# Products of the graph convolution made before the degrees are known, scaled in place, and x loaded a second time

## The diff under test

The weights of the convolution are loaded in the first block, and the 49 products are made there, each copied unscaled from PSUM to the place of the same window in X. In the second block, once `dis` is known, VectorE scales four groups of seven windows in X and ScalarE the other three, window by window; SyncE stores each group from X to the table, waits for all stores, and issues the load of x into X again, without waiting for it. Who adds to X in the third block waits for that second load, group by group. The windows' samples are counted five at a time instead of ten, the step that splits the keys stands behind the scaling on VectorE, and the ten loads of the attention's weights are issued by ScalarE behind its first two batches of one-hot matrices instead of by SyncE at the block's start.

```diff
-        for g in range(SLOTS // 10):
-            w0 = g * 10
-            for w in range(w0, w0 + 10):
+        each = t["per_count"]
+        for g in range(SLOTS // each):
+            w0 = g * each
+            for w in range(w0, w0 + each):
                 link(dve.tensor_scalar(t["junk"], t["bc"][:, :], t["ids"][:, w:w + 1], 0.0,
                                        ALU.is_lt, ALU.add, accum_out=row_f[:, w:w + 1]))
-            s = slice(w0, w0 + 10)
+            s = slice(w0, w0 + each)
             link(dve.tensor_scalar(row_f[:, s], row_f[:, s], t["low"][0], t["low"][1], ALU.add, ALU.max))
             link(dve.tensor_copy(row_i[:, s], row_f[:, s]))
             dve.sem_inc(t["rows_known"], 1)
...
-            if w % 10 == 0:
-                pool.wait_ge(t["rows_known"], w // 10 + 1)
+            if w % t["per_count"] == 0:
+                pool.wait_ge(t["rows_known"], w // t["per_count"] + 1)
...
-                  load_signal=64, ids=spot_id, low=(-1.0, 0.0), keys=gnn_keys, per_signal=10)
+                  load_signal=64, ids=spot_id, low=(-1.0, 0.0), keys=gnn_keys, per_signal=10, per_count=5)
...
-        def x_landed(eng, signals, g):
-            eng.wait_ge(signals[g], x_signal(g))
+        def x_landed(eng, signals, g, times=1):
+            eng.wait_ge(signals[g], times * x_signal(g))
...
                 load_x(sp, s_in)
+                for c in range(2):
+                    sp.dma_start(gw[:, c, :], gnn_w[c * P:(c + 1) * P, :]).then_inc(gw_in, 16)
                 swap_sync(sp, te)
...
-                for w in range(W + 1):
+                for w in range(W + 3):
                     if w < W:
                         if w >= 2:
                             act.wait_ge(turned, w - 1)
                         act.activation(xn[:, w % 2, :], X[:, w, :], ACT.Identity,
                                        bias=shift[:, w:w + 1], scale=rinv[:, w:w + 1]).then_inc(normed, 1)
-                    if w:
+                    if 0 < w <= W:
                         act.wait_ge(turned, w)
                         act.activation(XT[:, :, (w - 1) * P:w * P], tp[(w - 1) % 2][:, :, :], ACT.Copy).then_inc(moved, 1)
+                    if w >= 3:
+                        act.wait_ge(h_mm, w - 2)
+                        act.activation(X[:, w - 3, :], hp[(w - 3) % 2][:, :], ACT.Copy).then_inc(h_kept, 1)
 
             @block.tensor
             def _(pe):
                 pe.wait_ge(c_in, 16)
-                for w in range(W):
-                    pe.wait_ge(normed, w + 1)
+                pe.wait_ge(gw_in, 32)
+                for w in range(W + 2):
                     if w >= 2:
                         pe.wait_ge(moved, w - 1)
-                    for c in range(2):
-                        mm = pe.transpose(tp[w % 2][:, c, :], xn[:, w % 2, c * P:(c + 1) * P], ident)
-                    mm.then_inc(turned, 1)
+                    if w < W:
+                        pe.wait_ge(normed, w + 1)
+                        for c in range(2):
+                            mm = pe.transpose(tp[w % 2][:, c, :], xn[:, w % 2, c * P:(c + 1) * P], ident)
+                        mm.then_inc(turned, 1)
+                    if w >= 2:
+                        v = w - 2
+                        if v >= 2:
+                            pe.wait_ge(h_kept, v - 1)
+                        for c in range(2):
+                            mm = pe.matmul(hp[v % 2][:, :], XT[:, c, v * P:(v + 1) * P], gw[:, c, :], start=(c == 0), stop=(c == 1))
+                        mm.then_inc(h_mm, 1)
...
-        gw = Mx
-        hb = [sb(f"hb{i}", [P, GROUP, D]) for i in range(2)]
-        hp = [pb(f"hp{i}", [P, D]) for i in range(2)]
+        pass_ps = pb("pass_ps", [P, D])
...
-        gw_in, h_mm, h_ok, step2 = sems("gw_loaded", "h_product", "h_scaled", "degree_step")
-        h_out = [sem(f"h_stored{i}") for i in range(2)]
-        LISTS_AFTER = 32
+        place_in, h_even, h_odd, h_out, step2 = sems("place_loaded", "h_even_scaled", "h_odd_scaled", "h_stored", "degree_step")
...
-                sp.dma_start(place[:, :], places).then_inc(gw_in, 16)
-                for c in range(2):
-                    sp.dma_start(gw[:, c, :], gnn_w[c * P:(c + 1) * P, :]).then_inc(gw_in, 16)
+                sp.dma_start(place[:, :], places).then_inc(place_in, 16)
...
+                tv = tab_gnn.rearrange("(p w) d -> p w d", w=W)
+                for g in range(W // GROUP):
+                    sp.wait_ge(h_odd if g % 2 else h_even, g // 2 * GROUP + GROUP if g % 2 else g // 2 + 1)
+                    sp.dma_start(tv[:, g * GROUP:(g + 1) * GROUP, :], X[:, g * GROUP:(g + 1) * GROUP, :]).then_inc(h_out, 16)
+                sp.wait_ge(h_out, 16 * (W // GROUP))
+                load_x(sp, s_in)
...
                      dve.tensor_scalar(tile_copy[:, :], tile_ps[:, :, 0], float(COPY_ROWS), None, ALU.mult))
                 lists_rows(dve, link, te)
                 dis_vector(dve, link)
-                lists_split(dve, link, te)
-                lists_place(dve, link, te, idx_i[:, :], spot[:, :])
+                for g in range(0, W // GROUP, 2):
+                    gs = slice(g * GROUP, (g + 1) * GROUP)
+                    dve.tensor_tensor(X[:, gs, :], X[:, gs, :], dis[:, gs].unsqueeze(2).to_broadcast([P, GROUP, D]),
+                                      ALU.mult).then_inc(h_even, 1)
...
                 link(dve.tensor_copy(passes_i[:, :], passes_f[:, 0:1]))
+                lists_split(dve, link, te)
+                lists_place(dve, link, te, idx_i[:, :], spot[:, :])
...
-                pe.wait_ge(gw_in, 48)
+                pe.wait_ge(place_in, 16)
...
-                for w in range(W):
-                    if w == LISTS_AFTER:
-                        lists_tensor(pe, te)
-                    if w >= 2:
-                        pe.wait_ge(h_ok, w - 1)
-                    for c in range(2):
-                        mm = pe.matmul(hp[w % 2][:, :], XT[:, c, w * P:(w + 1) * P], gw[:, c, :], start=(c == 0), stop=(c == 1))
-                    mm.then_inc(h_mm, 1)
+                lists_tensor(pe, te)
...
                 act.wait_ge(dis_ok, 1)
-                tv = tab_gnn.rearrange("(p w) d -> p w d", w=W)
-                for w in range(W):
-                    g, b = w // GROUP, w // GROUP % 2
-                    if w % GROUP == 0 and g >= 2:
-                        act.wait_ge(h_out[b], 16 * (g // 2))
-                    act.wait_ge(h_mm, w + 1)
-                    act.activation(hb[b][:, w % GROUP, :], hp[w % 2][:, :], ACT.Copy, scale=dis[:, w:w + 1]).then_inc(h_ok, 1)
-                    if w % GROUP == GROUP - 1:
-                        act.wait_ge(h_ok, w + 1)
-                        act.dma_start(tv[:, g * GROUP:(g + 1) * GROUP, :], hb[b][:, :, :]).then_inc(h_out[b], 16)
-                for b in range(2):
-                    act.wait_ge(h_out[b], 16 * ((W // GROUP + 1 - b) // 2))
+                for g in range(1, W // GROUP, 2):
+                    for w in range(g * GROUP, (g + 1) * GROUP):
+                        act.activation(X[:, w, :], X[:, w, :], ACT.Copy, scale=dis[:, w:w + 1]).then_inc(h_odd, 1)
...
                     w = sums[0]
+                    if w % GROUP == 0:
+                        x_landed(dve, s_in, w // GROUP, 2)
                     dve.wait_ge(summed, (w + 1) * TPW)
                     dve.scalar_tensor_tensor(X[:, w, :], ps[w % 3], dis[:, w:w + 1], X[:, w, :],
                                              ALU.mult, ALU.add).then_inc(added, 1)
...
             def _(sp):
-                for c in range(2):
-                    sp.dma_start(wkv[:, c, 0:D], wk_t[c * P:(c + 1) * P, :]).then_inc(w_in, 16)
-                    sp.dma_start(wkv[:, c, D:2 * D], wv_t[c * P:(c + 1) * P, :]).then_inc(w_in, 16)
-                    sp.dma_start(wq_sb[:, c, :], wq[c * P:(c + 1) * P, :]).then_inc(w_in, 16)
-                    sp.dma_start(wo_sb[:, c, :], wo_t[c * P:(c + 1) * P, :]).then_inc(w_in, 16)
-                sp.dma_start(gkv, lnkv[0:1, :].to_broadcast([P, 2 * D])).then_inc(w_in, 16)
-                sp.dma_start(bkv, lnkv[1:2, :].to_broadcast([P, 2 * D])).then_inc(w_in, 16)
                 sort_sync(sp, ta, load_gat)
                 swap_sync(sp, ta)
                 lists_sync(sp, ta, 2)
...
                 onehots(0)
                 onehots(1)
+                for c in range(2):
+                    act.dma_start(wkv[:, c, 0:D], wk_t[c * P:(c + 1) * P, :]).then_inc(w_in, 16)
+                    act.dma_start(wkv[:, c, D:2 * D], wv_t[c * P:(c + 1) * P, :]).then_inc(w_in, 16)
+                    act.dma_start(wq_sb[:, c, :], wq[c * P:(c + 1) * P, :]).then_inc(w_in, 16)
+                    act.dma_start(wo_sb[:, c, :], wo_t[c * P:(c + 1) * P, :]).then_inc(w_in, 16)
+                act.dma_start(gkv, lnkv[0:1, :].to_broadcast([P, 2 * D])).then_inc(w_in, 16)
+                act.dma_start(bkv, lnkv[1:2, :].to_broadcast([P, 2 * D])).then_inc(w_in, 16)
```

(10 more changed lines are left out.)

## The computation

```python
def _L0_gnn_ref(x, W, edge_index):
    N = x.shape[0]
    src, dst = (edge_index[0], edge_index[1])
    h = x @ W
    deg = jax.ops.segment_sum(jnp.ones_like(dst, dtype=h.dtype), dst, num_segments=N)
    deg_inv_sqrt = jnp.where(deg > 0, jax.lax.rsqrt(jnp.maximum(deg, 1)), 0.0)
    norm = deg_inv_sqrt[src] * deg_inv_sqrt[dst]
    msgs = h[src] * norm[:, None]
    return jax.ops.segment_sum(msgs, dst, num_segments=N)
...
xn = _layernorm(x, axis=-1)
x = x + _L0_gnn_ref(xn, L0_gnn_W, edge_index) + _L0_mix_ref(xn[None], ...)[0]
x = x + _L0_ffn_ref(_layernorm(x, axis=-1)[None], ...)[0]
```

## The kernel as it stood

| what | value |
|---|---|
| median of 3 runs | 2767.77 us (2765.93 to 2769.09) |
| the profiled execution's own time | 2763.04 us |
| its span in the profile | 2761.2 us |
| TensorE busy | 1706.5 us (62%) |
| VectorE busy | 1337.2 us (48%) |
| ScalarE busy | 1011.0 us (37%) |
| GpSimd busy | 1769.3 us (64%) |
| HBM read, written | 176.72 MB, 61.79 MB |

### Its profile

How to read it: one execution, slowest core, us unless ns; L and a number is a source line. 1 busy time by engine, 2 the same in 40 slices (tenths; PEclk the granted TensorE clock), 3 DMA queues, 4 the chain that set the end, 5 groups by cost and what they waited for, 6 DMA issues and landing times. The chain is left out here.

```text
span 2761.2 us, 25285 instructions
## 1 busy us (share of the span) xinstructions
PE 1706.5 (62%) x6320; PEld 1271.7 (46%) x6320; DVE 1337.2 (48%) x3324; ACT 1011.0 (37%) x2386; POOL 1769.3 (64%) x1810
## 2 busy tenths in 40 slices
PE   0400078877777760277777767887788887787008
PEld 0200065555444440145554456766666666676006
DVE  8998715665899778512310022333333333333356
ACT  7700044454333330134454322444434444434106
POOL 1000617777777777777777777777777777777730
PEclk9999999999655575579986679999999999999559
DMA  4002333333333485433333311111111111111408
GB/s 109 0 8 71 120 134 102 102 102 102 114 98 105 128 274 179 107 104 101 98 105 105 105 39 43 27 42 42 42 42 42 27 42 42 42 42 41 163 5 321
DMA packets 104065, 242.70 MB, mean 88 GB/s; under 512 B 34305, under 2 KB 53547, under 8 KB 100912
## 3 DMA queue, kind: packets, MB, share of 16 engines
q0 software_dynamic: 72464, 135.26, 19.1%
q1 hardware_dynamic: 30512, 100.10, 10.0%
q10 hardware_dynamic: 1008, 6.42, 0.6%
HBM read 176.72 MB, written 61.79 MB: 86 GB/s over the span
## 5 line engine op out<-in xcount | busy, mean ns | idle before, releaser
L1423 POOL DMA_INDIRECT a_rows<-tab_gat,a_stage x760 | 727.1, 957 | 236.7 <-issue 231.3
L1216 POOL DMA_INDIRECT row_buf<-tab_gnn,tile_lists x557 | 555.0, 996 | 210.8 <-issue 189.8
L1395 PE MATMUL sum_ps<-row_buf,Dr 128*128 128x256 f32 x1114 | 424.9, 515 | 292.3 <-DMA row_buf<-tab_gnn,tile_lists 291.5
L1614 PE MATMUL yp<-room 128*128 128x256 f32 x1568 | 410.3, 424 | 180.9 <-ACT room L1637 180.9
L1395 PEld LDWEIGHTS sum_ps<-row_buf,Dr 128*128 128x128 f32 x1114 | 249.8, 248 | 441.6 <-DMA row_buf<-tab_gnn,tile_lists 265.8
L1614 PEld LDWEIGHTS yp<-room 128*128 128x128 f32 x1568 | 333.5, 216 | 252.6 <-ACT room L1637 188.0
L1254 ACT ACTIVATE Dr<-cst,tile_lists 128x128 f32<-128x128 f32 x833 | 254.4, 387 | 515.0 <-PE sum_ps L1395 510.3
L1604 PE MATMUL hid<-XT,room 128*128 (+2 forms) x1600 | 352.5, 376 | 11.9 <-PEq L1060 11.9
L1216 POOL DMA_INDIRECT room<-tab_gnn,tile_lists x276 | 275.5, 998 | 84.1 <-issue 73.1
L1604 PEld LDWEIGHTS hid<-XT,room 128*128 128x128 f32 x1600 | 301.0, 191 | 51.6 <-issue 12.0
L1449 DVE TENSOR_TENSOR a_e<-a_rows,kept 128x20 f32<-128x20 f32 x152 | 29.3, 193 | 524.3 <-DMA a_rows<-tab_gat,a_stage 518.1
(11 more groups left out here) (323 smaller groups left out, 2156.3 us busy)
## 6 DMA issues: line engine op xcount, KB each, us to landing
y_rest<-y_sb SPq DMA_DIRECT2D x24, 1024.0 KB, 4.0
XT<-y_rest SPq DMA_DIRECT2D x34, 512.0 KB, 13.2
src_rowsa<-room SPq DMA_DIRECT2D x32, 512.0 KB
a_rows<-tab_gat,a_stage POOLq DMA_INDIRECT x760, 2.3
row_buf<-tab_gnn,tile_lists POOLq DMA_INDIRECT x557, 2.8
room<-y_rest SPq DMA_DIRECT2D x14, 512.0 KB, 15.5
tab_gnn<-hb ACTq DMA_DIRECT2D x7, 896.0 KB, 3.6
X<-in_x SPq DMA_DIRECT2D x7, 784.0 KB, 17.2
```

The source lines that it names most:

```text
L1216: pool.indirect_dma_start(rows[t % ROWS], None, tab_gnn, row_index(idx_i, t)).then_inc(landed[t % ROWS // 2], 16)
L1395: pe.matmul(ps[w % 3], Dr[:, t % (2 * BATCH_D), :], rows[t % ROWS], start=(j == 0), stop=(j == TPW - 1)).then_inc(summed, 1)
L1423: pool.indirect_dma_start(rows[:, q, r, :], None, tab_gat, row_index(stage[:, q, :], r)).then_inc(landed[q], 16)
L1614: mm = pe.matmul(yp[e_][:, v, :], hh[:, e_, k, v * P:(v + 1) * P], w2_sb[:, e_, k, :], start=(k == 0), stop=(k == FT - 1))
```

## Expected

GpSimd was taken to bound the kernel from the first gather on. That gather was to come 22 us earlier, near 383 instead of 405.09 us, less 2 us for the reload and late weights: 2748 us, range 2738 to 2758.

## On the chip

Run time stayed within half a per cent, down by 0.43%.

| | before | after |
|---|---|---|
| median | 2769.09 us (5 runs, 2765.93 to 2769.87) | 2756.74 us (5 runs, 2753.62 to 2759.43) |
| ratio, with its 95% interval | | 0.9957 [0.9946, 0.9967] |
| the profiled execution's span | 2761.2 us | 2754.9 us |

The change takes about 12 us off, 0.43%, where 20 were forecast. (The profiled execution of the kernel before, 2763.04 us, was itself 6 us under its median, so the two spans lie closer than the medians.)

A forecast was written before the change was run, and what follows sets the result against it.

The forecast's parts named there:

- GpSimd bounds the kernel from the first gather on: From the first gather: GpSimd's waits for the sums never exceed 0.3 us, so an earlier first gather ends the kernel equally earlier.
- The convolution's products and their copies into X are free under the first sort: Before the degrees are known: the 49 products and their copies move under the first sort, which VectorE sets.
- Counting the windows' samples five at a time instead of ten: At the search's start: five counts of 751 ns fewer ahead, 3.8 us earlier, so the norm is known near 351.5.
- Stores of the scaled table from 353.7: Between norm and gathers: seven stores land between 369 and 379, the reload's issue takes 7.2 us, first gather near 383.
- 2 us off for the reload beside the gathers and the weights behind it: At the first gathers: the reload runs beside some 15 us of them, attention's weights behind it; 2 us of gain lost.
- The strongest way to be slower: First gathers: GpSimd stands for the reload's 25 us, late weights push the second sort 5 past slack; 2775 us, slower 0.04.

## Review

### Why the forecast held, and which term of it was far too small

The main cause of the measured outcome: the first gather of the table starts 24.3 us earlier, and the second load of x takes about 15 of them back. With that load left out (the output then lacks the residual x) the kernel took 2739.5 us (ratio to before 0.9901), with it 2756.7 (0.9957): 15.5 us, good to some 5 us by the intervals of the two ratios. In the traces GpSimd's waits for the sums grew by 15.4 us.

The forecast was 22 us won at the first gather, less 2 for the reload: 2748 us, range 2738 to 2758. That 2756.7 lies inside the range is partly luck. With both terms at their measured size the same sum gives, from the 2767.8 us of the kernel before, 2767.8 - 24.3 + 15.5 = 2759.0 us, just outside; the five runs, from 2753.6 to 2759.4 us, scatter by more than that.

- **GpSimd bounds the kernel from the first gather on, so an earlier gather is an earlier end: right.** It carried through to the last gather from the table, 8.5 us earlier in the trace, which is the 24.3 won less the 15.4 us of added waits within 0.4. Without the reload the first gather came 25.4 us earlier than before and the kernel ended 26.2 us earlier.
- **The convolution's products and their copies into X are free under the first sort: right.** The last copy starts at 157.3 us; the sort ends near 264, as before.
- **Counting the windows' samples five at a time instead of ten starts the search 3.8 us earlier, so that the norm (the inverse root of the degrees) is known near 351.5 us: right.** The search started 4.1 us earlier (273.66 against 277.78), and the norm was written from 351.32 to 351.53.
- **Stores of the scaled table from 353.7, landed between 369 and 379, then the issue of the reload, first gather near 383: right, on the early side.** The stores started at 353.73 and were through at 371.63, at 413 GB/s, which is the rate of the kernel's last stage (415) and not the 259 GB/s of its first load. The first gather came at 380.76. The issue of the reload was not the only thing that held it: with no reload it came at 379.71, as VectorE's last copy of the tile lists ends at 378.0 us.
- **2 us off for the reload beside the gathers and the weights behind it: wrong, it was 15.5.** This term was mis-sized, and two things were in it. The forecast saw what a late row costs, and not what a late weight costs: it looked for the harm of late weights in VectorE's second sort, and only in its worst case. It struck elsewhere and sooner. The attention's first product stands in TensorE's program before the sums of tile 10 (a tile is the 128 rows of one gather); the weights landed at 412 us, 31 us after the first gather where it had been 9; TensorE stood 7.75 us before that product, its sums behind it, and GpSimd, at most twelve tiles ahead, waited 11.2 us. With that product and all later ones asked for 16 tiles later (one constant, by which ScalarE's part of them moves along), the weights came as late, the wait was gone and the kernel took 2743.5 us (0.9919): about 10.5 of the 15.5 us. The other 5 go with rows that land late beside the reload: waits of 1.2 to 2.0 us, 4.6 in all, stayed in that run. That the late product is the larger part is shown; how much the late rows cost is not settled, as the interval of that run (0.9906 to 0.9933) meets the one without the reload (0.9886 to 0.9916), and in the traces the stretch from the first to the last gather was only 0.8 us longer with the product later than without the reload (1187.7 against 1186.9 us).
- **The strongest way to be slower (GpSimd standing for all of a 25 us reload, then the second sort past its slack): it did not come, though rows and weights were both late.** Rows went on landing beside the reload, only later (a median of 8.9 us from issue to landing between 371 and 412 us, where 2.8 was usual before), and with the attention's products asked for later the longest wait left was 2.0 us. VectorE's second sort had time to spare: when it was done, VectorE stood 11.2 us for sums in the kernel before and 13.8 us in the changed one.

Why the weights were late was settled too. It was not that ScalarE issues them behind its one-hot matrices: with their issue put back on SyncE at the start of the third block, behind the reload, they landed at 413.7 us and the kernel took 2756.0 us (0.9965). Without the reload, but still issued by ScalarE, they were used at 394.7. With the reload ahead of them they share DMA engines that were busy all the time from 381 to 412 us (shares of 0.97 to 1.03). The Trainium skill, "DMA: Bandwidth & Descriptors", section "Issuing engines are not separate DMA queues", says that DMAs run on the same engines whichever engine started them, and that issuing from several saves only issue time. The two landings, 412.0 and 413.7 us, agree with it. On TensorE, the Trainium skill, "TensorE: Matmul & The Clock Gate", section "Step-by-step: what each phase is for", states that matmuls stay in program order and only weight loads are pulled ahead. The sums that stood behind the product until 418.3 us agree with it.

Putting the weights ahead of the reload on SyncE's queue, both at the start of the third block, brought them in at 392.2 us, and the kernel to 2748.8 us (0.9932). That gained less than asking for the product later: the reload then lies wholly beside the gathers, and GpSimd's waits for the sums add up to 10.7 us. How much of what late rows cost could be hidden, by placing it still later or in smaller pieces, was not tried.

### What to carry to other kernels

When a transfer is moved so that it precedes another in the DMA engines, look for the first instruction in any engine's program that waits for the second one, and for what stands behind that instruction in the same program: TensorE, which kept the order of its program here, passed one late operand on to GpSimd, which waited for its other results. Price the move as bytes over the rate seen with all traffic together, not as issue time: from 370 to 420 us the DMA engines moved 11.0 MB (reload, weights and gathered rows), which at the 259 GB/s of the first load is an estimated 42 us, and the weights landed 40.4 us after the reload's first issue. And when an earlier start brings less than its lead, follow the bounding engine's waits from the new start: the give-back is there, with its releaser.

### What the runs showed of the hardware beyond that

- Stores from SBUF to HBM in seven transfers of 896 KB ran at 413 GB/s. The loads of x from HBM ran at 259 GB/s alone (20 to 30 us in the kernel before), and beside gathers and weights the total was 249 to 298 GB/s, with the DMA engines busy all the time in each case. The forecast had taken the whole span between the two as open. It is not a matter of loads against stores alone: late in the kernel before, with only loads of 512 KB under way (2701.5 to 2704.0 us) and the DMA engines as busy (1.02), 385 GB/s were moved, as the last figure of this window shows (the one before it is the DMA share). Why the loads of x are slower is not shown.

```profile
...
2701.50:2704.00 2.50, 2.50 (x13) 2.22 (x12) 2.28 (x6) 2.31 (x7) 0.00 (x0) 1.00 1.02 385
...
```

- Behind a reload that fills the DMA engines, some issues became slow: ScalarE's last issue of a weight took 6.5 us in the changed kernel, and SyncE's up to 5.0 us each when the weights followed the reload on its queue, where such an issue took 0.43 us in the kernel before. Full engines alone do not do it, as ScalarE's nine issues before that one took 0.33 to 0.45 us beside the same reload; what does was not tested.
